# Reordered start and end of a block attention stage, and of the up products in the last feed-forward block

## What was changed

Block attention: among the values the query and key projections come after every third tile in place of every fourth, and ScalarE copies out the first two keys; the scores of pair 0 follow the last value tile directly, and the first turns are written out by hand with scores 0 and 1 ahead. From turn 11 in place of 12 the first half is expanded. VectorE adds the residual ahead of the reciprocal of the turn, and so does it with the low part of the projected half, which ScalarE copies out ahead of that turn's exponentials. ScalarE takes the standard deviations at the start of turn 16. In the tail the first gated half is turned after two of the four products of the second up half, and the second one after the first four down products; the down products are ordered by the half that they read.

```diff
-    EXPAND_AT = CH + 4
+    EXPAND_AT, INVERSE_LATE = CH + 3, CH + 4
 # TensorE
             def score(w):
-                if w == 0:
-                    pe.wait_ge(v_ready, 2 * tiles)
-                else:
+                if w < 2:
+                    pe.wait_ge(v_ready, 2 * tiles - 2 + w)
+                if w >= 1:
                     pe.wait_ge(masked, 2 * w - 1)
...
             def mix(w):
-                if w >= 1:
+                if w == 0:
+                    pe.wait_ge(v_ready, 2 * tiles)
+                else:
                     pe.wait_ge(oT_lo_ready, w)
...
-                if u % 4 == 3:
-                    (project_q, project_k)[u // 4 % 2](u // 8)
-            project_q(AHEAD)
-            for w in range(PAIRS + 3):
+                if u % 3 == 0 and u:
+                    n = u // 3 - 1
+                    if n < 4:
+                        (project_q, project_k)[n % 2](n // 2)
+            score(0)
+            project_q(2)
+            score(1)
+            project_k(2)
+            project_q(3)
+            turn(0)
+            project_k(3)
+            turn(1)
+            project_q(4)
+            for w in range(2, PAIRS + 3):
 # ScalarE
+            def k_out(w):
+                act.wait_ge(k_done, w + 1)
+                c = chunk_of(w)
+                act.activation(kT[:, w % SLOTS, :], proj_ps[:, :], ACT.Identity,
+                               bias=core.bias_cols[:, 11 + c:12 + c]).then_inc(k_ready, 1)
...
+            act.activation(spare[:, 0:1], core.eps[:, 0:1], ACT.Exp).then_inc(spared, 1)
+            k_out(0)
+            k_out(1)
             for w in range(PAIRS + 2):
+                if w == PAIRS:
+                    rows.scalar_std(act, range(0, 4), 4)
                 if 1 <= w <= PAIRS:
                     turned_out(2 * w - 2)
+                if w == CH + 3:
+                    projected_out(0)
                 if w < PAIRS:
                     exponent(2 * w)
-                if w == PAIRS:
-                    rows.scalar_std(act, range(0, 4), 4)
...
                     turned_out(2 * w - 1)
-                if w == CH + 3:
-                    projected_out(0)
 # VectorE
-                if u % 4 == 3:
-                    (q_out, k_out)[u // 4 % 2](u // 8)
-            q_out(AHEAD)
+                if u in (3, 9):
+                    q_out(u // 6)
             dve.wait_ge(consts, 1)
-            for w in range(PAIRS + 3):
+            mask_scores(0)
+            q_out(2)
+            mask_scores(1)
+            inverse(0)
+            k_out(2)
+            mask_scores(2)
+            q_out(3)
+            inverse(1)
+            mask_scores(3)
+            k_out(3)
+            inverse(2)
+            q_out(4)
+            for w in range(2, PAIRS + 3):
...
+                if w == CH + 3:
+                    projected_lo(0)
+                if EXPAND_AT < w <= EXPAND_AT + 4:
+                    add_residual(w - EXPAND_AT - 1)
                 if w < PAIRS:
                     inverse(2 * w)
                 if w + AHEAD + 1 < PAIRS:
                     q_out(w + AHEAD + 1)
-                if w == CH + 3:
-                    projected_lo(0)
                 if EXPAND_AT < w <= EXPAND_AT + 4:
                     i = w - EXPAND_AT - 1
-                    add_residual(i)
                     dve.wait_ge(residual, i + 1)
                     rows.vector_stats(dve, chain, range(i, i + 1))
-                if EXPAND_AT <= w < PAIRS:
+                if INVERSE_LATE <= w < PAIRS:
                     inverse(2 * w + 1)
 # tail, TensorE
+            up(0, range(dk)).then_inc(up_done, 1)
+            up(1, range(2))
+            turn_hg(0)
+            up(1, range(2, dk)).then_inc(up_done, 1)
+            down(0, 0)
+            turn_hg(1)
+            down(1, 0)
+            down(0, 1).then_inc(down_done, 1)
+            down(1, 1).then_inc(down_done, 1)
```

More of the change, by code:

```diff
@@ L470, in phase_block_attention @@
     mask = sb("a_mask", [P, P], F32)
+    spare, spared = sb("a_spare", [P, 1], F32), core.sem("a_spared")
     *S_ps, proj_ps = core.banks
@@ L679, in _ @@
             ln.scalar_hi(act, 3)
+            act.wait_ge(spared, 1)
         @block.vector
@@ L743, in _ @@
                     mask_scores(2 * w)
-                if 1 <= w <= EXPAND_AT:
+                if 1 <= w <= INVERSE_LATE:
                     inverse(2 * w - 1)
@@ L1774, in _, with up, turn_hg, down @@
             last.then_inc(routed, 1)
-            for half in range(2):
-                for k in range(dk):
+            def up(half, ks):
+                for k in ks:
                     last = pe.matmul(up_ps[half][:, :], xT[:, k, :], a[:, k, half * HALF:(half + 1) * HALF],
                                      start=(k == 0), stop=(k == dk - 1))
-                last.then_inc(up_done, 1)
-            for half in range(2):
+                return last
+            def turn_hg(half):
                 pe.wait_ge(hg_ready, half + 1)
                 turn(hgT_ps[half], hg[:, half * HALF:(half + 1) * HALF]).then_inc(hg_turned, 1)
[L1783 to L1787, removed]
+            def down(n, half):
+                pe.wait_ge(hgT_ready, half + 1)
+                for c in range(4 * half, 4 * half + 4):
+                    last = pe.matmul(down_banks[n][:, parts[n]], hgT[:, c, :], bm[:, c, parts[n]],
+                                     start=(c == 0), stop=(c == C - 1))
+                return last
+            up(0, range(dk)).then_inc(up_done, 1)
[7 more added lines that the diff above has]
+            down(1, 1).then_inc(down_done, 1)
         @block.scalar
```

## The computation

```
x = x + attn_a(layernorm(x))   # convolution to q, k, v of width 128; 16 heads of 64; causal blocks of 128
x = x + ffn(layernorm(x))      # 64 experts of rank 16, the top 16 gated by a softmax
x = x + attn_b(layernorm(x))   # grouped attention
x = x + ffn(layernorm(x))

# inside attn_a, after the convolution, per block of 128 tokens:
qh, kh, vh = q @ wq + bq, k @ wk + bk, v @ wv + bv
p = softmax(where(causal, (qh / 8) @ kh.T, -1e9))
o = (p @ vh) @ wo + bo
return o @ proj_w + proj_b

# ffn: h = x @ A.T ; out = ((h * gate) @ B) * 2
```

## The kernel as it stood

| | |
|---|---|
| time, median of 3 runs | 420.24 us (420.18 to 420.74) |
| profiled execution, its own time | 420.75 us |
| span of its slowest core (5) | 419.0 us; the eight cores 414.8 to 419.0 |
| granted TensorE clock, mean by core | 0.991 (core 5) to 1.000 |
| busy | PE 397.2 us (95%), DVE 253.4 (60%), ACT 194.0 (46%), POOL 113.1 (27%) |
| block attention in the trace | about 72 to 194 us |
| tail in the trace | about 393 to 419 us |

### Profiler output for the unedited kernel

How to read it: one execution, slowest core, us unless ns; L and a number is a source line. 1 busy time by engine, 2 the same in 40 slices (tenths; PEclk the granted TensorE clock), 3 DMA queues, 4 the chain that set the end, 5 groups by cost and what they waited for, 6 DMA issues and landing times. The chain is left out here.

```text
span 419.0 us, 6440 instructions; the slowest of 8 cores (414.8 to 419.0 us)
## 1 busy us (share of the span) xinstructions
PE 397.2 (95%) x2276; PEld 286.1 (68%) x2276; DVE 253.4 (60%) x741; ACT 194.0 (46%) x525; POOL 113.1 (27%) x111
## 2 busy tenths in 40 slices
PE   8899999979999999978999999999999999999997
PEld 8788787856777766656777878787786543433555
DVE  3768401975776767777864454555495788991330
ACT  0711101037888887764522122233244377888420
POOL 0756500913333333313925300000071001110000
PEclk9999999998999999999999999999999989999999
DMA  7970000750000000002200000000030000000000
GB/s 198 299 231 6 0 0 2 221 195 2 2 0 2 2 0 2 2 0 69 82 2 0 2 2 0 2 0 0 2 125 1 2 0 2 1 2 0 2 0 25
DMA packets 9487, 15.52 MB, mean 37 GB/s; under 512 B 1120, under 2 KB 4960, under 8 KB 9456
## 3 DMA queue, kind: packets, MB, share of 16 engines
q1 hardware_dynamic: 9136, 14.56, 11.5%
q10 hardware_dynamic: 320, 0.56, 0.5%
HBM read 14.86 MB, written 0.26 MB: 36 GB/s over the span
## 5 line engine op out<-in xcount | busy, mean ns | idle before, releaser
L639 ACT ACTIVATE a_prob<-a_prob,a_neg_max 128x128 f32<-128x128 f32 x128 | 49.6, 389 | 18.1 <-DVE a_neg_max L704 18.1
L527 POOL TENSOR_TENSOR a_prob<-a_prob,a_row_inv 128x512 f32<-128x512 f32 x32 | 33.3, 1041 | 63.5 <-DVE a_row_inv L711 63.5
L1649 DVE TENSOR_REDUCE g_neg_part<-bank 128x1 f32<-128x512 f32 x64 | 41.9, 686 | 9.0 <-PE bank L1416 8.3
L1615 ACT ACTIVATE g_prob<-g_b 128x512 f32<-128x512 f32 x64 | 34.2, 600 | 7.0 <-PE g_b L1439 6.6
L704 DVE CUSTOM_DVE_ANT_0 a_prob<-bank,a_mask 128x128 f32<-128x128 f32 x128 | 28.8, 284 | 2.4 <-PE bank L555 2.4
L1024 ACT COPY f_h_sb<-f_up 128x512 f32<-128x512 f32 x16 | 9.4, 587 | 43.4 <-PE f_up L28 43.4
L398 PE MATMUL c_conv<-c_ln_xT_lo,conv_hi 128*128 128x512 f32 x72 | 29.1, 404 | 0.0
L398 PE MATMUL c_conv<-c_ln_xT_hi,conv_hi 128*128 128x512 f32 x72 | 28.6, 397 | 0.0
L1416 PE MATMUL bank<-g_k_op,g_q_op 64*128 64x512 f32 x64 | 26.6, 470 | 0.3 <-DVE g_neg_part L1649 0.3
L26 PE MATMUL bank<-f_b_hi,f_hg_lo 128*128 128x512 f32 x64 | 25.5, 399 | 0.5 <-DVE f_hg_lo L944 0.4
L647 ACT COPY a_probT<-a_T 128x512 f32<-128x512 f32 x32 | 18.6, 582 | 15.4 <-PE a_T L565 15.4
(11 more groups left out here) (299 smaller groups left out, 961.3 us busy)
## 6 DMA issues: line engine op xcount, KB each, us to landing
raw<-in_conv_w SPq DMA_DIRECT2D x3, 768.0 KB, 13.0
raw<-in_AT SPq DMA_DIRECT2D x1, 2048.0 KB, 11.4
raw<-in_Bm SPq DMA_DIRECT2D x1, 2048.0 KB, 16.5
x<-in_x SPq DMA_DIRECT2D x6, 256.0 KB, 12.8
gqa_raw<-in_qwT SPq DMA_DIRECT2D x1, 1024.0 KB, 6.6
b_ow<-in_owT SPq DMA_DIRECT2D x1, 1024.0 KB, 6.0
x<-in_x ACTq DMA_DIRECT2D x2, 256.0 KB, 6.5
raw<-in_wq SPq DMA_DIRECT2D x1, 512.0 KB, 11.1
```

Source lines behind the costliest of these rows:

```text
L527: pool.tensor_tensor(p, p, bcast(row_inv[:, n, :], P), ALU.mult).then_inc(prob_ready, 1)
L639: last = act.activation(p, p, ACT.Exp, bias=neg_max[:, n, j:j + 1], scale=-1.0, accum_out=row_sum[:, n, j:j + 1])
L1615: act.activation(prob[:, e % SLOTS, :], E_ps[e % RING][:, :], ACT.Exp, scale=SCALE).then_inc(exp_ready, 1)
L1649: dve.tensor_reduce(neg_part[:, n, j, h:h + 1], S_ps[m % RING][:, :], AX_X, ALU.max, negate=True)\
```

## Timing with the edit

Run time went down by 0.61%.

The changed kernel took 417.63 us (median of 4 runs, 416.95 to 418.28), beside 420.21 us for the kernel before. The ratio is 0.9939, with a 95% interval of 0.9916 to 0.9963: faster by some 2.6 us, about 0.6%. Runs in which cores of a die had a lower granted clock throughout and took some per cent longer are left out of all comparisons.

What follows compares the result with a forecast made beforehand. TensorE was taken to bound the attention stage, so removed waits move its end until another engine is last. Gains of 2.5, 1.7, 0.3 and 0.3 us sum to 4.8, taken as 4.4: 415.8 us, range 413.8 to 418.2.

Steps and rivals of the forecast that it cites:

- The start: First turns of block attention: with pair 2's scores sooner, masks and exponentials start about 1.8 us sooner; gain 2.5 us.
- The middle: Middle of block attention: TensorE's waits for residuals (2.1 us) and a low part (1.3 us) go; gain 1.7 of 3.4 us.
- The end: End of block attention: statistics come sooner, but the square root stands ahead of a turned copy TensorE needs; gain 0.3 us.
- The tail: Tail: the 0.35 us gap ahead of the second turn closes, the store still follows the last down product; gain 0.3 us.
- ScalarE would pace the late turns: Late turns of block attention, without projections: ScalarE needs about 5.1 us a turn, so they become its own.

## Review

### Why the prediction was right in its direction and too large in its gain

The prediction added 2.5 us for the start of block attention, 1.7 us for waits removed in its middle, 0.3 us for its end and 0.3 us for the tail, and took 4.4 us of these 4.8; the kernel gained 2.6 us (ratio 0.9939, 0.9916 to 0.9963).

- **The start: right.** With the new start alone the kernel took 0.9937 of the time before, as much off as the whole change, where 2.5 us were forecast. This is the main cause of the measured gain: the stage went from about 122.0 us, on three cores whose clock had fallen behind the wait of 1.77 us in the old start, to 118.9 us on all cores, 3.1 us less. On the cores whose clock had held there it was 1.6 us. The other 1.5 us went with the clock: on the slowest core, where the stage had taken 121.5 us, it was granted at 0.58 from 93.4 to 97.5 us of the old profile, and with the new start it stays at its upper level, 2.4 GHz. The waits of the new start are 1.8 us in all (0.30, 0.84, 0.41 and 0.24), where the prediction counted 2.4. How much each edit of the start brought (the scores right behind the values, the sooner projections, the first keys by ScalarE) was not separated.

- **The middle: wrong, and the step that cost the forecast.** The step was that the waits for residuals (2.1 us) and for one low part (1.3 us) go, and that 1.7 of these 3.4 us are gained. The waits for residuals fell to 0.7 us, and a wait of 0.7 us for a low part came up at another place. The stage became 0.7 us longer than with the start alone on six of eight cores (119.6 beside 118.9), and 0.4 us shorter on two. The prediction had not priced the expansion moved to turn 11. TensorE's turn 11 takes 5.54 us without a wait when no expansion stands in it, and the added products made it 6.76 us; turn 15, which lost an expansion, is not shortened (7.30 us beside 7.31), since a copy by ScalarE ends last there. With the expansions put back at turn 12, and the square root back behind the first copy of turn 16, the stage takes 117.5 us on all cores and the kernel 416.14 us, 0.9891 of the time before. So the residuals and low parts ahead of the reciprocals, and the projected half ahead of the exponentials, are worth 1.4 us on top of the start, if the expansions stay where they were; 1.7 was forecast.

- **Why moving 0.69 us of products cost 2.1 us.** Turns 11 to 13 took 20.35 us with the move and 18.18 without it; turns 14 and 15 took the same. Turn 11 grew by 1.22 us: 0.69 of products, a wait of 0.25 for the projected half's low part, and 0.28 between the products around that wait, which start further apart than elsewhere. Turn 12 grew by 0.18. Turn 13 grew by 0.77, and 0.71 of them are the wait ahead of its mix. The profile puts it down to ScalarE, but the copy that this mix needs had ended 2.7 us before it. The low part that it needs ended 0.14 us before it, on VectorE, behind the statistics of the first expanded rows, which came a turn sooner too, into a turn in which VectorE still copies a query projection out. Without the move, no statistics stand there, the low part is ready, and the mix runs without a wait. This is read from the program and the times; no run moved the statistics alone.

- **The end: right in kind, and on six cores gone with the clock.** The forecast was 0.3 us from sooner statistics less a late square root. From the first turn of turn 16 to the end of the stage it takes 12.8 us on the two cores whose clock held, 1.1 us less than the 13.9 us with the start alone, and 13.9 us on the six others: there the wait of 2.5 us is followed by a stretch granted at 0.66. With the late statistics the end takes 13.9 us whether the clock falls or not, as TensorE then waits 1.3 us for rows and a low part when it doesn't.

- **The tail: right, and larger.** 0.3 us was forecast from a gap of 0.35 us. The tail took 20.61 us in place of 21.17 on every core of every run that has it, so 0.56 us.

Together, on a core whose clock fell in both kernels: 3.1 - 0.7 + 0.6 = 3.0 us, and the time of the slowest core moved by 2.6. Which core is slowest also depends on the stages between, which the change leaves as they were: they took 199.3 to 199.6 us on fifteen of the sixteen cores of the two profiles, and 200.6 on the slowest core of the old one, whose clock fell there too (343 to 347 us).

The claim that ScalarE would pace the late turns fits the trace: its first copies of turns 14 and 15 start at 168.45 and 173.88 us in the changed kernel, 5.43 us apart, beside the 5.1 us that were assumed. Of them, 0.81 us is idle time between two copies, in which TensorE refills the one bank of turned probabilities. With the second copies of turns 14 and 15 given to VectorE the first turn of turn 16 came only 0.2 us sooner, but there VectorE's copy held up the inverses that GpSimd waits for, so that run does not decide it. The timeline of ScalarE, changed kernel, in turns 14 to 16:

```profile
168.45 0.58 ACT L668 COPY a_probT<-a_T 128x512 f32<-128x512 f32 x1 [1.29 <-PE a_T L568]
...
172.49 0.58 ACT L668 COPY a_probT<-a_T 128x512 f32<-128x512 f32 x1
173.88 0.58 ACT L668 COPY a_probT<-a_T 128x512 f32<-128x512 f32 x1 [0.81 <-PE a_T L568]
...
177.92 0.58 ACT L668 COPY a_probT<-a_T 128x512 f32<-128x512 f32 x1
178.52 1.28 ACT L117 ACT_TABLE_LOAD   x1
179.81 0.30 ACT L117 ACTIVATE std<-mv,eps 128x4 f32<-128x4 f32 x1
```

The Trainium skill, "Perfetto Trace Analysis", section "Optimization Strategy", says that a gap which repeats on the engine that should be saturated can mean that there isn't enough on-chip memory for the next tile. This trace is in keeping with it: 0.81 to 0.85 us stand ahead of the first copy in most turns, and one bank holds all turned probabilities. A second bank was not tried.

### What to carry to other kernels

Before work is moved to an earlier turn of a pipeline, read for both turns which engine ends last in each: here the three products were free in the turn they left, where TensorE waits for another engine, and cost more than their length in the turn they entered, where it had no wait. Look also at what follows the moved work on the other engines: here the statistics moved with it, ahead of a low part that TensorE needs. When waits of the main engine are removed, look for them under other names, and check the name against the program's own waits. And what a fall of the clock costs depends on the waits behind it: here it took back the 1.1 us of the sooner statistics where TensorE had no long wait left, and cost nothing where 1.3 us of waits stood behind it.

### What was not expected of the hardware

The clock's fall differs from core to core in one execution. Behind the wait of 2.5 us in turn 16 of the changed kernel it fell on six cores and held on two, with the same instructions. Behind a wait of 1.80 us at the same place, with the expansions at turn 12, it fell on two (to 0.57 in the 4 us that follow, core 1) and held on six; behind one of 1.88 us, with two copies given to VectorE, it fell on four; and in the kernel before it fell there on one core, behind 0.75 us (to 0.62 in 4.5 us, core 3). So the length of the last wait alone doesn't tell it. The price differs as well: 1.5 us in the old start on three cores, 0.9 on the fourth, 1.1 in turn 16 of the changed kernel, and nothing in that turn of the kernel before or with the expansions at turn 12.

The table load ahead of the square root took 1.28 us, and the square root started 1.29 us after the load's start. The Trainium skill, "ScalarE: Activation LUTs", section "What ACT_TABLE_LOAD costs", gives 1,283 ns for the load and a drain of about 1,380 ns beside it. The load agrees with the trace. A drain of that length doesn't show: the load starts 0.02 us after the copy before it ends (177.92 + 0.58 = 178.50), and for this kernel the measurement decides.
